# Both batches' state parts of a chunk issued together on two column tiles, four buffers for decayed values, channel decays a unit later

### What does this kernel compute?

```python
def _ssd_chunk_scan(x, dt, A, Bm, Cm, Dh):
    ...
    Yd = jnp.einsum('bcln,bcsn,bhcls,bcshp->bclhp', Cc, Bc, Lmat, xc)
    decay_states = jnp.exp(Acum[..., -1:] - Acum)
    states = jnp.einsum('bcln,bhcl,bclhp->bchpn', Bc, decay_states, xc)
    chunk_decay = jnp.exp(Acum[..., -1])
    def step(carry, inp):
        s, dec = inp
        new = dec[..., None, None] * carry + s
        return (new, carry)
    ...
    Yo = jnp.einsum('bcln,bchpn,bhcl->bclhp', Cc, prev, jnp.exp(Acum))
    Y = Yd + Yo + xo * Dh[None, None, None, :, None]
...
x = _layernorm(x + _L0_attn_ref(x, ...), axis=-1)
x = _layernorm(x + _L0_xattn_ref(x, ctx_1024, mask_BxS2_bk1, ...), axis=-1)
x = _layernorm(x + _L0_ffn_ref(x, ...), axis=-1)
```

### Which lines change?

The two state matmuls of a chunk, one per batch, are no longer issued each at the end of its own unit's `chunk_out`, but both, back to back, at the end of the second batch's `chunk_out`. They write 32 neighbouring PSUM partitions each. For this the decayed values `xde` get four buffers in place of two, so that VectorE's wait for a free buffer reaches four units back. ScalarE takes the exponentials of the channels' decays after the first of the three value evictions of units 1 and 3, not at the end of units 0 and 2, and VectorE multiplies the channels' scores at the end of units 2 and 4, not 1 and 3.

```diff
--- before.py
+++ after.py
@@ -105,7 +105,7 @@
         c_q = m.put("c_q", [P, NCH // 2, CH], F32)
         g_m = m.put("g_m", [P, 2, 4, CH], F32)
         xdt = m.put("xdt", [P, 2, NH, HD], F32)
-        xde = m.put("xde", [P, 2, NH, HD], F32)
+        xde_even = m.put("xde_even", [P, 2, NH, HD], F32)
         state = m.put("state", [P, DI], F32)
         d_all = m.put("d_all", [P, 2, NH], F32)
 
@@ -128,6 +128,7 @@
         w_rows = m.put("w_rows", [P, 9, D], F32)
         w_t = m.put("w_t", [P, 2, DK, P], F32)
         keep = m.put("keep", [80, T], F32)
+        xde_odd = SbufMap(nc, v_at + 13 * V_TILE, v_at + 14 * V_TILE).put("xde_odd", [P, 2, NH, HD], F32)
         m = SbufMap(nc, v_at + 14 * V_TILE, v_at + 16 * V_TILE)
         dt_raw = m.put("dt_raw", [80, T], F32)
         dt_neg = m.put("dt_neg", [80, T], F32)
@@ -554,10 +555,10 @@
                     decays(n)
                 for v in range(4 * n + 1, 4 * n + 4):
                     v_out(v)
-                if n == 0:
-                    channel_decays(0, cd_early, slice(64, 128), 2)
-                if n == 2:
-                    channel_decays(1, cd_late, slice(0, 128), 4)
+                    if v == 4 * n + 1 and n == 1:
+                        channel_decays(0, cd_early, slice(64, 128), 2)
+                    if v == 4 * n + 1 and n == 3:
+                        channel_decays(1, cd_late, slice(0, 128), 4)
 
             def split(g):
                 act.wait_ge(w_ld, 32 * (g + 1))
@@ -853,13 +854,14 @@
                                   causal[:].unsqueeze(1).to_broadcast([P, 2, CH]), ALU.mult).then_inc(gm_done, 1)
 
             def decayed_scores(n):
+                c, b = divmod(n, B)
                 e = em[:, n % 2]
                 dve.wait_ge(l_exp, n + 1)
                 if n < UNITS - B:
                     dve.wait_ge(xdt_done, n + 1)
-                    if n >= 2:
-                        dve.wait_ge(s_pe, n - 1)
-                    dve.tensor_tensor(xde[:, n % 2], xdt[:, n % 2], e[:, :, CH - 1].unsqueeze(2).to_broadcast([P, NH, HD]), ALU.mult).then_inc(xde_done, 1)
+                    if n >= 4:
+                        dve.wait_ge(s_pe, n - 3)
+                    dve.tensor_tensor((xde_even, xde_odd)[c % 2][:, b], xdt[:, n % 2], e[:, :, CH - 1].unsqueeze(2).to_broadcast([P, NH, HD]), ALU.mult).then_inc(xde_done, 1)
                     dve.wait_ge(xde_done, n + 1)
                 dve.wait_ge(gm_done, 4)
                 for half in range(2):
@@ -909,9 +911,9 @@
                 if n in (2, 4, 6):
                     chunk_state(n // 2 - 1)
                 decayed_scores(n)
-                if n == 1:
+                if n == 2:
                     channel_scores(cd_early, slice(64, 128), 0)
-                if n == 3:
+                if n == 4:
                     channel_scores(cd_late, slice(0, 128), 1)
             gated(UNITS - 1)
 
@@ -1440,12 +1442,13 @@
                             mm = pe.matmul(ps[HD * h:HD * (h + 1), 3, t * CH:(t + 1) * CH], state[q, HD * at:HD * (at + 1)], decayed[q, at],
                                            start=False, stop=t == CT - 1)
                 mm.then_inc(y_pe1, 1)
-                if c < NCH - 1:
-                    at = 64 * ((c + 1) % 2) + 32 * b
+                if c < NCH - 1 and b:
                     pe.wait_ge(xde_done, n + 1)
                     if c >= 1:
                         pe.wait_ge(st_done, c)
-                    pe.matmul(ps[at:at + 32, 4], tok[:, NCH * b + c, 0:32], xde[:, n % 2].rearrange("p h d -> p (h d)"), start=True, stop=True).then_inc(s_pe, 1)
+                    for own in range(B):
+                        at = 64 * ((c + 1) % 2) + 32 * own
+                        pe.matmul(ps[at:at + 32, 4], tok[:, NCH * own + c, 0:32], (xde_even, xde_odd)[c % 2][:, own].rearrange("p h d -> p (h d)"), start=True, stop=True).then_inc(s_pe, 1)
 
             values(0)
             pe.wait_ge(bc_ld, 16 * 8)
```

### What does the profiler show before the change?

How to read it: one execution, slowest core, us unless ns; L and a number is a source line. 1 busy time by engine, 2 the same in 40 slices (tenths; PEclk the granted TensorE clock), 3 DMA queues, 4 the chain that set the end, 5 groups by cost and what they waited for, 6 DMA issues and landing times.

```text
span 547.1 us, 7648 instructions
## 1 busy us (share of the span) xinstructions
PE 505.2 (92%) x2948; PEld 292.3 (53%) x2951; DVE 452.4 (83%) x599; ACT 355.0 (65%) x444; POOL 58.0 (11%) x63
## 2 busy tenths in 40 slices
PE   6899898999989999999999999999999999996634
PEld 3345676777865555554545455664454554544323
DVE  5696487967577889989898989649899999958986
ACT  1868856665046667575767658346788978748874
POOL 5000033434410000000000000000000100002221
PEclk9999899999999999999999999999999999998697
DMA  6414600002301000000000000222000000000001
GB/s 158 153 19 88 122 19 20 20 2 78 97 20 38 1 21 19 20 1 20 20 2 19 19 20 1 67 72 103 20 2 19 0 1 2 2 0 0 20 20 38
DMA packets 25524, 18.71 MB, mean 34 GB/s; under 512 B 3984, under 2 KB 24384, under 8 KB 25488
## 3 DMA queue, kind: packets, MB, share of 16 engines
q1 hardware_dynamic: 25200, 18.18, 11.9%
q10 hardware_dynamic: 288, 0.05, 0.1%
HBM read 16.58 MB, written 1.25 MB: 33 GB/s over the span
## 4 chain that ended last, share of the span: by engine, by line
PE 76%; DVE 10%; ACT 8%; issue 3%; DMA 1%; POOL 1%; ACTq 0%; POOLq 0%; DVEq 0%
PE ps L1582 20%; PE ps L1570 17%; PE ps L1531 12%; PE ps L1400 8%; PE ps L1616 4%; PE ps L1592 3%; PE ps L1365 2%; PE ps L1431 1%; ACT e_buf L595 1%; PE ps L1473 1%; DVE fs L1184 1%; PE ps L1343 1%; DVE xc L806 1%; DMA w_rows<-in_L_attn_W_in_dram 1%; PE ps L1440 1%
## 5 line engine op out<-in xcount | busy, mean ns | idle before, releaser
L595 ACT ACTIVATE e_buf<-ps,m_bias 128x1024 f32<-128x1024 f32 x128 | 135.7, 1111 | 35.1 <-PE ps L1570 34.9
L1582 PE MATMUL ps<-e_buf,v_all 128*64 128x512 f32 x512 | 117.3, 598 | 0.0
L996 DVE TENSOR_SCALAR e_buf<-e_buf 128x2048 f32<-128x2048 f32 x64 | 78.1, 1220 | 23.3 <-ACT e_buf L595 23.2
L1007 DVE TENSOR_TENSOR e_sum<-e_sum,e_buf 128x2048 f32<-128x2048 f32 x31 | 70.8, 2285 | 0.4
L1582 PEld LDWEIGHTS ps<-e_buf,v_all 128*64 128x64 f32 x512 | 33.9, 136 | 67.0 <-issue 61.8
L1570 PE MATMUL ps<-q_hi,k_hi 64*128 64x512 f32 x256 | 57.5, 445 | 0.9 <-ACT e_buf L595 0.8
L1570 PE MATMUL ps<-q_lo,k_hi 64*128 64x512 f32 x256 | 50.7, 391 | 0.0
L1570 PE MATMUL ps<-q_hi,k_lo 64*128 64x512 f32 x256 | 50.4, 389 | 0.0
L1570 PEld LDWEIGHTS ps<-q_hi,k_hi 64*128 64x128 f32 x256 | 24.0, 183 | 39.5 <-issue 33.6
L1365 PE MATMUL ps<-x_t,w_t 128*128 128x512 f32 x72 | 35.1, 630 | 3.7 <-ACT w_t L457 3.6
L532 ACT ACTIVATE v_all<-ps 128x512 f32<-128x512 f32 x32 | 19.1, 598 | 27.6 <-PE ps L1400 27.6
(11 more groups left out here) (219 smaller groups left out, 949.4 us busy)
## 6 DMA issues: line engine op xcount, KB each, us to landing
ctx_raw<-in_ctx_dram SPq DMA_DIRECT2D x8, 256.0 KB, 5.1
w_raw<-in_L_xattn_Wq_dram SPq DMA_DIRECT2D x16, 128.0 KB, 2.2
w_raw<-in_L_xattn_Wkv_dram SPq DMA_DIRECT2D x16, 128.0 KB, 2.3
wf_raw<-in_L_ffn_w_dram SPq DMA_DIRECT2D x2, 1024.0 KB, 6.3
x_in<-in_x_dram SPq DMA_DIRECT2D x2, 512.0 KB, 4.1
w_rows<-in_L_attn_W_in_dram SPq DMA_DIRECT2D x2, 512.0 KB, 7.2
wv_raw<-in_L_xattn_Wkv_dram SPq DMA_DIRECT2D x1, 1024.0 KB, 9.2
cd_late<-ac_dram SPq DMA_DIRECT2D x4, 256.0 KB, 8.4
```

The source lines that it names most:

```text
L595: act.activation(e_buf[:, u % SLOTS, t], ps[:, 2 * t:2 * t + 2], ACT.Exp, bias=m_bias[:, col:col + 1], scale=AD ** -0.5).then_inc(e_done, 1)
L996: dve.tensor_scalar(e, e, E_LO, E_HI, ALU.max, ALU.min).then_inc(clip_done, 1)
L1007: dve.tensor_tensor(e_sum[:], e_sum[:], e_buf[:, u % SLOTS], ALU.add).then_inc(sum_done, 1)
L1582: mm = pe.matmul(ps[AD * h:AD * (h + 1), 4 + g % 2], v_all[:, JT * b + jt, p * P + AD * h:p * P + AD * (h + 1)], e_buf[:, u % SLOTS, t, h] ...
```

### What were the times without the change?

| what | value |
|---|---|
| median of 3 runs | 548.01 us (547.27 to 548.41) |
| time of the profiled execution | 548.81 us |
| its span | 547.1 us |
| TensorE matmul busy | 505.2 us, 92% |
| VectorE busy | 452.4 us, 83% |
| ScalarE busy | 355.0 us, 65% |
| granted clock of TensorE, mean | 0.978 |
| chain that ended last | TensorE 76%, VectorE 10%, ScalarE 8% |

### Faster or slower?

The edit saved 1.1% of the run time.

The changed kernel takes 541.33 us (4 runs, 540.18 to 542.52) against 547.64 us for the kernel before (4 runs beside it). The ratio is 0.9892, 95% interval 0.9868 to 0.9916: it is faster by 6.3 us. The profiled execution took 540.3 us, its span 538.6 us.

A forecast was written before the change was run, and what follows sets the result against it. From 56 to 146 us the chain was taken as TensorE's own instructions plus the gaps ScalarE cuts into it. The terms 2.5 + 1.8 + 1.8 + 2.05 - 0.6 = 7.5 us saved gave 540.6 us, range 538.8 to 543.2.

The forecast's parts named there:

- The state parts: Scan on TensorE: two issued together cost little more than one, about 0.1 us extra each; 2.5 us saved.
- The first exponential of the channels' decays: Unit 1: without cd_early TensorE resumes at about 62.3, not 64.09, saving 1.8 us, and full clock saves 1.8 us more.
- The second exponential: Unit 3: cd_late holds TensorE until 86.30 where 84.5 would do; 1.8 us saved, plus 0.25 for slower gap matmuls.
- What is given back: ScalarE's crowding in unit 1, perhaps 0.3 us, and a new 0.3 us TensorE wait for the channels' scores in unit 4.
- The later stages: After the scan: they are TensorE's and should only move forward.
- The strongest way to the other side: Scan: late channels' scores in both units, no column-tile overlap, waits of 4 us or more each; near 549.5 us, slower 0.03.

### Why the predicted time held, and what it left out

The prediction was 540.6 us, in a range of 538.8 to 543.2; the median is 541.33 us, 6.3 us under the kernel before. The cause of the gain is that TensorE, which alone sets the length of the scan, lost two waits for ScalarE, a stretch at half clock behind the first, and the time of three of the six state parts. The scan went from 84.61 to 76.63 us, 7.98 us less; the prediction's terms for it add up to 7.5. That the time came so close is in part luck: the scan gave 0.5 us more than its terms, and the whole kernel 1.7 us less than the scan.

- The state parts (one matmul per batch and chunk, for the carried state): it said that two of them on neighbouring column tiles, that is 32 neighbouring output partitions each, overlap almost fully, judged from the heads' score products that already ran so, and put 2.5 us on it. The mechanism held, and the term was a little small, as it charged 0.1 us extra to each pair: with the pairing alone the scan was 2.94 us shorter, and a pair took 0.98 us where one part took 0.97. With both parts issued late but apart the whole gain was gone and 0.6 us more, so it is that they stand together and not the later place; about 0.9 us of that loss is the lone part's two turns between narrow and wide matmuls.
- The first exponential of the channels' decays on ScalarE: it said 1.8 us of waiting and 1.8 us of half clock behind it. Right: with that exponential alone put back the scan took 3.63 us more, 1.8 of it the wait and 1.9 the matmuls slowed by half clock, with a granted clock of 0.56 to 0.59 in the stretches behind it.
- The second exponential: it said 1.8 us of waiting and 0.25 us for slower matmuls. With it alone put back the scan took 1.83 us more, 0.2 us under the forecast.
- What is given back: it allowed 0.3 us for ScalarE's crowding in unit 1 and 0.3 us for a new wait of TensorE for VectorE's channel scores in unit 4. Both were sized too high. The wait is there, in that unit and for that operation, and 0.17 us long; the first value tile of unit 2, behind ScalarE's later exponential, takes 1.48 us, and 1.39 with that exponential put back, 0.1 us. With the scores put back on VectorE the scan took 0.23 us less, so moving them was the one part of the change that cost time.
- The later stages: it said that they only move forward. The attention did (346.54 and 346.59 us). What it left out is the tail, 61.0 us before and 62.6 us after in the two traces, with the same instructions and a mean granted clock of 0.83 and 0.77. This could leave the measured gain at 6.3 us with 7.98 us gone from the scan, but with one trace of each kernel it isn't shown that the change made the tail longer, and the cause stays open.

The strongest way to the other side was no overlap and long waits for VectorE in both units. The trace has a pair in the time of one part, and 0.17 us as the only wait for VectorE in the scan.

### What carries over to other kernels?

Where one engine alone makes up the chain, look for the off-path work of another engine that stands between two of its handovers: 1.9 us of exponentials that nobody needed yet, ahead of a PSUM eviction, cost TensorE 3.6 us, and later in the same queue, behind the unit's evictions of the gaps, 0.1 us. Matmuls of 32 output partitions belong side by side: a second one next to the first was nearly free, and one alone between wide matmuls cost 0.3 us above its own 0.86. When a change moves work on several engines, undo each engine's part alone: here the move of VectorE's scores cost 0.2 us and could be left out.

### What did the runs show of the hardware?

Idle time of TensorE that differs little had different effects on its clock. In unit 1, 1.8 us without a matmul were followed by a fall to half speed (1.2 GHz) in all three kernels that have this wait: the one before, the pairing alone, and the first exponential put back. In unit 3, 1.5 us without a matmul left it at full (2.4 GHz) in all three kernels that have that wait: the one before, the pairing alone, and the second exponential put back. The matmuls' own share of the time differs as well: 6.00 of 8 us around the first wait, 7.46 of 9 around the second in the kernel before. Which of the two matters, or neither, wasn't tested, and each kernel has one trace. The stretch around the second wait in the kernel before (PE busy first, granted clock behind POOL):

```profile
80.00:89.00 9.00, 7.46 (x36) 5.81 (x36) 7.29 (x11) 6.33 (x8) 3.42 (x3) 1.00 0.01 3
```

Parts of the kernel that are the same to the instruction differ by more than the change's smaller terms. The attention lay within 0.2 us in all eight traces (346.54 to 346.73 us), but the tail between 61.0 and 63.2 us. In the kernel before, the first eight projections of the opening took 5.73 us; in the seven other traces 3.65 to 4.01. These are the chain of waits at those projections, before and then after:

```profile
9.86 5.73 PE ps L1365 x8
```

```profile
9.70 3.71 PE ps L1367 x8
```

The durations say that this is the clock. In the kernel before, a projection that starts between 10.8 and 12.6 us takes 1.06 us, and one that starts at 14.1 us or later 0.59 us, which is what one takes in the kernel after at 11.1 us already:

```profile
12.58 1.06 PE L1365 MATMUL ps<-x_t,w_t 128*128 128x512 f32 x1
14.12 0.59 PE L1365 MATMUL ps<-x_t,w_t 128*128 128x512 f32 x1
```

```profile
11.09 0.59 PE L1367 MATMUL ps<-x_t,w_t 128*128 128x512 f32 x1
```

The column for the granted clock reads 1.00 over all of this, but the first clock level in that trace is recorded only at 13.9 us, as full, and at 7.7 to 10.6 us in the seven others; where no level is recorded the column shows full. An estimate from this: 4.04 us at half speed (9.86 to 13.9) do 2.02 of the 3.71 us of work, the other 1.69 follow at full speed, 5.73 us in all, as measured. The two other traces in which the eight take longer than 3.71 us, 4.01 and 3.98, are the ones whose first level is recorded after 10 us. So 2.0 of the 2.17 us by which the opening is longer in the trace before come of when the clock rose in that execution, ahead of everything that the change touches.

The tail's clock is recorded: from some point between 512 and 517 us on the kernel after runs at half clock what the kernel before, 10.1 us later, ran at full. The first two lines are the kernel before, the next two the kernel after, in stretches that hold about the same work.

```profile
522.00:527.00 5.00, 2.16 (x18) 1.42 (x20) 4.15 (x12) 3.81 (x5) 1.04 (x2) 1.00 0.08 26
527.00:532.00 5.00, 1.35 (x7) 0.34 (x5) 4.83 (x11) 3.34 (x4) 0.54 (x1) 1.00 0.08 28
```

```profile
512.00:517.00 5.00, 2.56 (x13) 1.42 (x14) 3.86 (x11) 3.72 (x5) 1.04 (x2) 0.62 0.08 26
517.00:522.00 5.00, 3.78 (x13) 1.48 (x11) 3.73 (x10) 2.73 (x4) 0.54 (x1) 0.50 0.08 28
```

The tail's length doesn't follow the length of the scan: 61.0 us with the decays and scores moved alone (scan 79.43), 62.6 with the state parts apart (80.21), 63.2 with the first exponential put back (80.26), 62.3 with the scores put back (76.40), each from one trace. Nor does the mean granted clock of the tail alone set its length: it was 0.83 in both tails of 61.0 us and 0.74 in the one of 63.2, but 0.81 in one of 62.6 and 0.77 in one of 61.8. Whether an earlier start of the tail makes its clock worse on the average stays open. The medians leave room for it: they moved by 6.3 us for 7.98 in the scan, but with the scores put back by 8.1 us (547.95 to 539.85) for 8.21.
